# Three of sixteen tiles' weighted sums moved from VectorE to GpSimd in the tail of a four-layer kernel

### Which function is being tuned?

```python
w_be = jnp.sum(topk_w[..., None] * onehot, axis=1)   # weight of expert e for sequence b
out = jnp.zeros_like(context_c)
for e in range(E):                                    # E = 4
    h = jax.nn.gelu(context_c @ ew1[e] + eb1[e], approximate=True)
    y = h @ ew2[e] + eb2[e]
    out = out + w_be[:, e][:, None, None] * mask[e][None, :, None] * y
shared = jax.nn.gelu(context_c @ sw1 + sb1, approximate=True) @ sw2 + sb2
return out + shared
```

### Which lines change?

GpSimd takes the sums of tiles 12, 13 and 14 (`POOLED`). For each term it does a product in place (`tensor_scalar` with the column of `wtok`) and an addition (`tensor_tensor`), each waiting on a semaphore for the one before it. It starts when the weights and the last result of tile 14 are there. VectorE keeps tiles 0 to 11, as six pairs spread over the same steps in which it did eight groups before, and tile 15. SyncE keeps the order of the output transfers.

```diff
+        POOLED = range(N_TILES - 4, N_TILES - 1)
...
             for r in range(N_TILES):
-                sp.wait_ge(out_ready, r + 1)
+                if r in POOLED:
+                    sp.wait_ge(pool_ready, r - POOLED[0] + 1)
+                else:
+                    sp.wait_ge(out_ready, r + 1 if r < POOLED[0] else r + 1 - len(POOLED))
...
+        @block.gpsimd
+        def _(pool):
+            steps = [0]
+            pool.wait_ge(wtok_ready, 1)
+            pool.wait_ge(y_ready, max(q for i, q, m in NETS if i in POOLED) + 1)
+            for i in POOLED:
+                row = X[:, :, i * TC:(i + 1) * TC]
+                for m in networks(i)[1:]:
+                    y = halves(routed_rows(i * TS, m))
+                    steps[0] += 1
+                    nc.gpsimd.tensor_scalar(y, y, wtok[:, i, m - 1:m], 1.0, ALU.mult, ALU.mult).then_inc(pool_step, 1)
+                    pool.wait_ge(pool_step, steps[0])
+                    ins = nc.gpsimd.tensor_tensor(row if m < E else y, y, row, ALU.add)
+                    if m < E:
+                        steps[0] += 1
+                        ins.then_inc(pool_step, 1)
+                        pool.wait_ge(pool_step, steps[0])
+                    else:
+                        ins.then_inc(pool_ready, 1)
...
-            pairs = [(i, i + 1) for i in range(0, N_TILES - 2, 2)] + [(N_TILES - 2,)]
+            pairs = [tuple(range(i, min(i + 2, POOLED[0]))) for i in range(0, POOLED[0], 2)]
```

More of the change, by code:

```diff
@@ L223, in build @@
             "mx_ready", "ex_ready", "sel_ready", "wsel_psum", "w_ready", "y_ready", "out_ready"))
+        pool_step, pool_ready = sem("pool_step"), sem("pool_ready")
         block = ctx.enter_context(nc.Block())
+        POOLED = range(N_TILES - 4, N_TILES - 1)
         flat = lambda t: t.rearrange("p a n -> p (a n)")
```

### What did one profiled run look like?

How to read it: one execution, slowest core, us unless ns; L and a number is a source line. 1 busy time by engine, 2 the same in 40 slices (tenths; PEclk the granted TensorE clock), 3 DMA queues, 4 the chain that set the end, 5 groups by cost and what they waited for, 6 DMA issues and landing times.

```text
span 1171.1 us, 70396 instructions
## 1 busy us (share of the span) xinstructions
PE 1123.8 (96%) x30286; PEld 1065.7 (91%) x30286; DVE 1011.1 (86%) x5846; ACT 604.5 (52%) x2836; POOL 0.2 (0%) x4
## 2 busy tenths in 40 slices
PE   7999999999999999998479999999999999999996
PEld 7999999999999999997479999999999999999996
DVE  6899999999999999999978888887888887877778
ACT  3444444444444444444346666665666665656574
POOL 0000000000000000000000000000000000000000
PEclk8999999999999999998569999999999999999999
DMA  5111011101101110110000000000000000000002
GB/s 200 31 32 30 19 32 31 30 20 32 32 21 29 31 32 19 31 27 26 2 2 4 3 3 4 3 3 3 3 3 3 3 3 3 3 3 3 3 4 72
DMA packets 10504, 24.71 MB, mean 21 GB/s; under 512 B 1992, under 2 KB 4688, under 8 KB 10192
## 3 DMA queue, kind: packets, MB, share of 16 engines
q1 hardware_dynamic: 9760, 20.14, 5.9%
q10 hardware_dynamic: 432, 0.08, 0.0%
HBM read 18.12 MB, written 2.10 MB: 17 GB/s over the span
## 4 chain that ended last, share of the span: by engine, by line
PE 91%; DVE 7%; issue 1%; ACT 1%; DMA 0%; ACTq 0%; DVEq 0%
PE bank L334 38%; PE bank L547 15%; PE bank L556 15%; PE bank L306 9%; PE bank L516 7%; PE bank L510 6%; DVE X L1285 1%; PE bank L411 1%; DVE X L1066 1%; DVE early L1146 0%; DVE pre L1061 0%; PE bank L402 0%; DVE rows_last L1285 0%; DMA pre<-in_ident 0%; DVE stage L1118 0%
## 5 line engine op out<-in xcount | busy, mean ns | idle before, releaser
L556 PE MATMUL bank<-Sh,early 128*128 128x256 f16 x1136 | 230.4, 273 | 4.9 <-DVE early L1146 4.9
L547 PE MATMUL bank<-early,Sh 128*128 128x128 f16 x2272 | 233.6, 220 | 0.5 <-DVE early L1088 0.5
L334 PE MATMUL bank<-h_parts,early 128*128 128x32 f16 x6120 | 217.9, 177 | 1.6 <-issue 0.9
L547 PE MATMUL bank<-early,Sl 128*128 128x128 f16 x1136 | 204.6, 220 | 0.0
L334 PEld LDWEIGHTS bank<-h_parts,early 128*128 128x128 f16 x6120 | 187.1, 96 | 10.2 <-issue 2.4
L334 PE MATMUL bank<-kept_parts,early 128*128 128x32 f16 x6096 | 189.5, 175 | 0.4 <-issue 0.3
L547 PEld LDWEIGHTS bank<-early,Sh 128*128 128x128 f16 x2272 | 183.3, 98 | 1.0 <-DVE early L1088 0.7
L758 ACT ACTIVATE early<-bank,eb1s 128x128 f32<-128x128 f32 x568 | 170.7, 356 | 16.9 <-PE bank L547 13.0
L334 PEld LDWEIGHTS bank<-kept_parts,early 128*128 128x128 f16 x6096 | 171.3, 96 | 0.5 <-issue 0.3
L510 PE MATMUL bank<-h_parts,Sl 128*128 128x8 f16 x3072 | 151.1, 167 | 18.6 <-DVE h_parts L1125 18.6
L556 PE MATMUL bank<-Sl,early 128*128 128x256 f16 x568 | 154.8, 273 | 0.0
(11 more groups left out here) (147 smaller groups left out, 2310.7 us busy)
## 6 DMA issues: line engine op xcount, KB each, us to landing
stage<-in_split SPq DMA_DIRECT2D x32, 384.0 KB, 3.3
out<-rows_last SPq DMA_DIRECT2D x16, 128.0 KB, 2.3
X<-in_xT SPq DMA_DIRECT2D x3, 512.0 KB, 11.1
pre<-in_c SPq DMA_DIRECT2D x1, 768.0 KB, 4.5
pre<-in_w SPq DMA_DIRECT2D x1, 768.0 KB, 6.6
pre<-in_u SPq DMA_DIRECT2D x1, 768.0 KB, 7.9
early<-in_eb SPq DMA_DIRECT2D x1, 640.0 KB, 4.1
X<-in_xT SPq DMA_DIRECT2D x1, 384.0 KB, 8.8
```

What stands on the lines that cost most here:

```text
L334: last = nc.tensor.matmul(psum[:, 0:copies, m, :], w[:, gate, k, m * P:(m + 1) * P], h[:, None, :].broadcast_to([P, copies, B]), start=Fal ...
L547: last = nc.tensor.matmul(out_, w[:, m, cols], x[:, h, k, :], start=k == 0 and n == 0, stop=k == K - 1 and n == 2)
L556: last = nc.tensor.matmul(acc, part[:, t % 3, j, :], w[:, m, f * D:(f + 1) * D], start=f == 0 and n == 0, stop=False, skip_group_check=True)
```

### How fast was the old version?

| | |
|---|---|
| time before, median of 3 (lowest to highest) | 1175.39 us (1172.64 to 1175.65) |
| the profiled execution's own time | 1172.91 us |
| its span | 1171.1 us |
| busy over the span: TensorE / VectorE / ScalarE / GpSimd | 1123.8 / 1011.1 / 604.5 / 0.2 us |
| weighted sums of tiles 0 to 14 (L1285) | 51 instructions, median 0.478 us, from 1138.3 us on |
| last evacuation of tile 14 (L1159) | starts at 1137.47 us |
| last instruction of VectorE | starts at 1167.95 us |
| one tile's output transfer, issue to landing, median | 2.3 us |

### What happened to the run time?

Run time stayed within half a per cent, up by 0.5%.

| | before | after |
|---|---|---|
| time, median of 6 runs (lowest to highest) | 1174.62 us (1172.64 to 1175.65) | 1181.20 us (1178.44 to 1182.57) |
| ratio of after to before | | 1.005, 95% interval 1.0038 to 1.0063 |
| the profiled execution's own time; its span | 1172.91; 1171.1 us | 1181.0; 1179.2 us |
| start of the weights `wtok` on VectorE | 1136.10 us | 1136.29 us |
| from there to the end of VectorE's last instruction | 32.33 us | 38.20 us |

The kernel is 0.5% slower (the medians alone differ by 6.6 us, 0.56%; the two profiled executions by 8.1 us). Up to the weights the two traces agree within 0.2 us; the tail behind them is 7.9 us longer.

What follows compares the result with a forecast made beforehand. VectorE was taken to bound the tail. Fewer sums would end it 3.5 us earlier, GpSimd's hold-up of 4.8 us turns that into 1.3 us later, 1176.7 us; predicted 1176.5 us, range 1171 to 1181.5.

Steps and rivals of the forecast that it cites:

- twelve sums less on VectorE: In the tail: VectorE loses 5.2 us of sums, and the end comes 3.5 us earlier if the engines don't disturb each other.
- GpSimd's hold-up: In VectorE's busiest stretch: half of GpSimd's 9.6 us, a guess, holds VectorE up, 4.8 us.
- what bounds the tail: In the tail: VectorE bounds, busy for 12.69 of 13.00 us and then 18.16 of 18.50 us.
- within 0.3%: Whole kernel: the time changes by at most 0.3% either way; chance 0.43.
- The route given for the slower side: In the tail: all of GpSimd's 9.6 us or more holds VectorE up, ending 6.1 us later, at 1181.5 us.
- the pair that now stands last: After the last low halves: eight sums, 3.2 us, replace tile 14's 2.0 us; 1.2 us of the gain is lost.
- 0.5 us for TensorE: In the tail: 0.5 us off the gain, as TensorE then waits for little and bounds in its turn.
- the 5.2 us of sums: On VectorE: eight sums at 0.395 us and tile 14's four at about 0.5 us, 3.2 + 2.0 us, taken away.
- late with tile 14: Output transfers: GpSimd should be in time, with 27 us before tile 14 is needed; slower instructions would set the end.

### Why the prediction came out as it did

**The main cause.** The kernel became 0.5% slower, 1181.20 us against 1174.62, because GpSimd's 24 instructions read SBUF while VectorE adds two SBUF operands, and VectorE's sums stretch from 0.395 us from start to start to 0.742 us in the first group, 0.70 us on the average of 19. With GpSimd's arithmetic left out and nothing else changed, VectorE's last instruction ended 7.7 us earlier (30.5 us from the start of the weights instead of 38.2), and the time was 1.0005 of the kernel before instead of 1.005. With the same GpSimd instructions added to the kernel before on scratch data, the time was 1.0067 of it and VectorE ended 7.5 us later. With GpSimd busy for 18.9 us with memsets, which read nothing, the time was 1.0002 of it and the sums kept their speed. Evacuations, which read one operand from PSUM and one from SBUF, kept their 0.41 us in the midst of stretched sums. That the reading does it is what these runs leave; reading without writing was not tried.

**The sum, as forecast and as measured.** The terms of the prediction were 3.5 us gained (twelve sums less on VectorE) and 4.8 us lost (GpSimd's hold-up), 1.3 us later in all. The trace of the change is 7.9 us longer behind the weights:

| term | forecast | measured |
|---|---|---|
| twelve sums less on VectorE, where they reach the end (GpSimd's arithmetic left out, against the kernel before) | -3.5 us | -1.8 us |
| GpSimd holds VectorE up (the change, against GpSimd's arithmetic left out) | +4.8 us | +7.7 us |
| output transfers (from VectorE's end to the span's, 4.7 against 2.7 us) | none | +2.0 us |
| sum | +1.3 us | +7.9 us |

**Right: what bounds the tail, and that the two engines disturb each other.** VectorE was named as the bound and contention as what turns the gain. The direction, somewhat slower, was right; but "within 0.3%" was held likelier, at 1176.5 us, and the measured 1181.20 us is near the range's upper end. The route given for the slower side, 9.6 us of GpSimd all held against VectorE, gives the measured time only by chance: it has neither the right size of the hold-up nor the transfers.

**Wrong: the size of the hold-up.** The step that failed took each instruction of GpSimd at 0.40 us or a little more, 9.6 us in all, and half of that as time for which VectorE is held up, 4.8 us. GpSimd took 0.80 us each, 19.1 us in all, and VectorE's 19 sums in that time took 13.3 us from start to start (4.45 for six, 4.23 for six, 4.63 for seven) instead of 19 x 0.395 = 7.5 us: 5.8 us. With the low-half differences between them VectorE was 6.0 us behind when GpSimd stopped. That is a third of GpSimd's 19.1 us, not half: the length was taken as half of what it was, and the share as too large. With both engines at work steadily VectorE got one sum done for each GpSimd instruction, so GpSimd's pace became VectorE's. The Trainium skill (SBUF — State Buffer, Who interferes with whom) says that a VectorE instruction with two SBUF inputs contends with a GpSimd one that reads SBUF, and not with one that only writes. By that rule the sums, and the low-half differences with their two SBUF inputs, should suffer, and the evacuations, which have one, and the memset run should not; the runs agree (two differences together took 1.41 and 1.08 us instead of 0.88). It also says that the one that comes second fully blocks; here a product, an addition and two sums took 1.48 us together, while their own undisturbed lengths add up to 0.48 + 0.72 + 2 x 0.395 = 1.99 us, so by the profile's lengths they partly overlap. For what part of its length an instruction reads, no run shows, so this doesn't refute the rule.

**A part of the hold-up is TensorE's clock.** This was not forecast. TensorE waited 2.30 and 2.42 us for late low halves, and its granted clock was then 0.53 and 0.50, which is the 1.2 GHz level, for some 3 us each; behind the second wait a run of 12 matmuls of 128 columns took 1.28 us instead of 0.67. With matmuls put into those waits the clock stayed at 1.00 and VectorE ended 1.6 us earlier, counted from the weights, in one trace; the median time, 1180.83 us, showed no gain. The 1.6 us are also about what is left of the 7.7 beside the 6.0 above, so that much came by way of the clock.

**Wrong: the gain.** The prediction took off 1.2 us for the pair that now stands last, and 0.5 us for TensorE, but didn't see that six pairs spread over the steps of eight groups start later and leave holes: with GpSimd's arithmetic left out VectorE was idle for 1.66, 0.21, 0.73 and 0.56 us, of which the kernel before had only the 0.21. So of the 5.2 us of sums 1.8 reached the end of VectorE's work, and the transfers took 2.0 us back: without any disturbance the change gained nothing. With the pairs where the kernel before had them and the transfers in a better order, still without GpSimd's arithmetic, the time was 0.26% below the kernel before.

**Missed: the transfers.** The prediction asked whether GpSimd would be late with tile 14, behind whose transfer tile 15's stands. It was early: done at 1157.4 us. What was late was tile 11, at 1173.6 us, and tiles 12, 13, 14 and 15 stood in line behind it, at 0.6 us for an issue. With tiles 12 to 14 sent out ahead of 10 and 11 the end came 2.0 us sooner after VectorE's.

### What carries over to other kernels?

Before work is moved from VectorE to GpSimd, look at what VectorE does at that time: if its instructions read two SBUF operands and GpSimd's read SBUF, don't count on two engines; here VectorE got one sum done for each GpSimd instruction, and twelve sums moved saved VectorE 5.2 us, cost it 6.0 us directly and 1.6 us more by TensorE's clock. Beside PSUM evacuations, or with GpSimd only writing, no such loss was seen. And when a tile changes its engine, put its transfer where it will be ready: a queue in order makes early tiles wait for the last one and then issues all of them at the end.

### What was not expected of the hardware?

- GpSimd feels the contention much less than VectorE: most products went from 0.48 to 0.53 us and most additions from 0.72 to 0.77 us (the longest took 0.99) beside sums that went from 0.395 to 0.742 us.
- Waits of TensorE of about the same length don't always cost the clock: after 2.30 and 2.42 us in the change it fell to half, after 2.49 and 2.97 us in the run with GpSimd work added to the kernel before it stayed at 1.00. A wait of 3.01 us near the end, the same one in two kernels, left it at 1.00 in the kernel before (1165.6 to 1167.1 us) and at 0.50 with GpSimd's memsets added (1165.9 to 1167.4 us). What decides stays open.
- Traces of the same untouched code differ by 2 us within the first 30 us: TensorE waited 6.1 us for an input transfer in the trace of the change and 8.1 us in that of the run with matmuls in the waits. Effects of 2 us in the tail are better read from a mark in the tail than from the whole time.
